# Adjacency ring of the routing stage in a dead buffer, with five pieces and the up weights loaded earlier

**Profiler page.** One profiled execution on the slowest core, in us unless ns is written; L12 is line 12 of the kernel. 1 busy time (PEld: TensorE's weight loads), 2 busy tenths in 40 slices (PEclk: granted clock), 3 DMA queues, 4 the chain that ended last, 5 costly groups with the idle time before them and its releaser, 6 DMA issues. The chain is left out here.

```text
span 1068.3 us, 23789 instructions
## 1 busy us (share of the span) xinstructions
PE 985.4 (92%) x6968; PEld 872.4 (82%) x6968; DVE 765.8 (72%) x2087; ACT 666.6 (62%) x1437; POOL 528.5 (49%) x545
## 2 busy tenths in 40 slices
PE   4999999999999968999999986888799999999997
PEld 3988998899988844677666775777699999899997
DVE  5777788777877647999999966989865554355553
ACT  4566555666566348988889834886555554455553
POOL 5233323333333207877778735466775445244445
PEclk9999999999999998999999997997899999999999
DMA  5311122111310032333333306962566542433330
GB/s 187 96 54 51 50 68 80 49 49 49 98 39 0 1 85 64 87 73 80 79 80 65 55 1 209 278 201 90 157 189 183 149 132 63 111 97 97 95 97 28
DMA packets 82555, 99.22 MB, mean 93 GB/s; under 512 B 9387, under 2 KB 68402, under 8 KB 82330
## 3 DMA queue, kind: packets, MB, share of 16 engines
q1 hardware_dynamic: 72842, 74.81, 26.4%
q0 software_dynamic: 8752, 21.25, 5.7%
q10 hardware_dynamic: 864, 1.97, 0.5%
HBM read 72.37 MB, written 27.02 MB: 93 GB/s over the span
## 5 line engine op out<-in xcount | busy, mean ns | idle before, releaser
L1869 DVE TENSOR_TENSOR x_tokens<-x_tokens,c_p_out 128x342 f32<-128x342 f32 x142 | 72.5, 511 | 56.4 <-ACT x_tokens L1668 54.0
L1596 POOL DMA_INDIRECT out<-x_tokens x71 | 68.9, 970 | 85.3 <-DVE x_tokens L1879 72.0
L1668 ACT ACTIVATE x_tokens<-c_p_agg 128x342 f32<-128x342 f32 x142 | 64.9, 457 | 70.5 <-PE c_p_agg L91 70.0
L1026 DVE SCALAR_TENSOR_TENSOR m_c<-m_p_x,m_vecs,m_c 128x506 f32<-128x506 f32 (+2 forms) x144 | 95.7, 735 | 5.7 <-ACT m_c L911 5.7
L1598 POOL DMA_INDIRECT sorted_scratch<-x_tokens x71 | 69.0, 972 | 59.7 <-DVE x_tokens L1879 48.6
L1565 POOL DMA_INDIRECT sorted_scratch<-rows,c_dest x64 | 66.2, 1035 | 37.4 <-DVE rows L1799 20.4
L1178 PE MATMUL m_p_zY<-m_xs,m_skip 128*64 128x256 f32 x240 | 65.7, 386 | 1.8 <-ACT m_zs L943 1.8
L1179 PE MATMUL m_p_zY<-m_W,m_xdt 128*64 128x256 f32 x240 | 64.9, 379 | 0.0
L2026 PE MATMUL c_p_log<-w,x_tokens 128*128 (+1 forms) x450 | 62.8, 275 | 0.0
L89 PE MATMUL c_p_agg<-w_hi,c_xT_hi 128*128 x142 | 57.7, 407 | 3.7 <-DVE c_xT_lo L1873 2.3
L1057 DVE TENSOR_TENSOR m_W<-m_dec,m_p_hG 128x1536 f32<-128x1536 f32 x32 | 54.6, 1747 | 6.0 <-ACT m_dec L962 3.4
(11 more groups left out here) (431 smaller groups left out, 3679.7 us busy)
## 6 DMA issues: line engine op xcount, KB each, us to landing
x_tokens<-sorted_scratch SPq DMA_DIRECT2D x142, 130.0 KB, 2.2
m_cum<-cum_scratch SPq DMA_DIRECT2D x16, 1024.0 KB, 7.8
g_adjT<-in_adjT SPq DMA_DIRECT2D x16, 512.0 KB, 4.0
g_adj<-in_adj SPq DMA_DIRECT2D x16, 512.0 KB, 5.1
c_adjT<-in_adjT SPq DMA_DIRECT2D x16, 512.0 KB, 6.4
x_tokens<-in_x SPq DMA_DIRECT2D x16, 256.0 KB, 5.1
sorted_scratch<-nothing SPq DMA_DIRECT2D x2, 1040.0 KB
sorted_scratch<-nothing SPq DMA_DIRECT2D x16, 130.0 KB
```

The lines of the kernel that those rows point to most:

```text
L1026: dve.scalar_tensor_tensor(out=out, in0=x, scalar=vecs[:, k * TAPS + tap:k * TAPS + tap + 1], in1=out, op0=ALU.mult, op1=ALU.add).then_inc ...
L1596: sent = pool.indirect_dma_start(out_dram, home, xg[:, b, RES:RES + P], None, bounds_check=NT * P - 1, oob_is_err=False)
L1668: act.activation(sl[:, i % 2], p_h1[i % 2][:, 0:HP], ACT.Silu).then_inc(q["sl_ready"], 1)
L1869: dve.tensor_tensor(g[:, i % D3], sl[:, i % 2], p_h3[i % 2][:, 0:HP], ALU.mult).then_inc(q["g_ready"], 1)
```

**Timings so far.**

- time, median of 3 runs: 1070.72 us (1070.24 to 1072.14)
- profiled execution, its time: 1070.33 us
- profiled execution, its span: 1068.3 us
- busy over the span: PE, VectorE (DVE), ScalarE (ACT): 92%, 72%, 62%
- mean granted clock of TensorE: 0.973
- third phase, first instruction: 644.17 us
- first product of the expert ticks: 753.08 us

**Reference program.**

```python
x = x + gnn0(layernorm(x), adj, ...)      # convolution, message passing, gated unit
x = x + mamba(layernorm(x), ...)          # scan in chunks of 128
x = x + gcn(layernorm(x), adj)            # graph convolution
x = x + moe(layernorm(x))                 # 8 experts of 341 hidden units, the best 2 for each token

def gcn(x, adj):
    d = (sum(adj, -1) + 1e-5) ** -0.5
    return einsum('bnm,bmo->bno', d[:, :, None] * adj * d[:, None, :], x @ weight) + bias

def moe(flat):
    probs = softmax(flat @ router_w.T); top2, idx = top_k(probs, 2); top2 /= sum(top2) + 1e-9
    h = silu(flat @ w1[e].T) * (flat @ w3[e].T)      # for each chosen expert e
    return sum(gate[e] * (h @ w2[e].T))
```

**Change tried.** The ring of `adjT`, `xs`, `aggT` and `xT2` no longer have buffers of their own in the third phase. They lie in `XT`, the turned tokens that the second phase reads, whose buffer now lives on. SyncE issues bias, GCN weight, router and five pieces of adjacency still in the second phase, the pieces once its last reads of `XT` are done. In the third phase it issues both raw up weights first; ScalarE makes their high parts in rounds 1 and 2, and VectorE their low parts in rounds 1 and 3.

```diff
 # second phase, SyncE
                 sp.dma_start(cum[:, s % 2], ...).then_inc(cum_in[s % 2], 16)
+            ahead.load_small(sp)
+            sp.wait_ge(q["z_done"], STEPS)
+            sp.wait_ge(q["y2_ready"], STEPS - 1)
+            for i in range(Ahead.ADJ):
+                ahead.load_adj(sp, i)
+class Ahead:
+    ADJ = 5
...
+        self.adj = XT[:, 0:self.ADJ * size].rearrange("p (b g h n) -> p b g h n", b=self.ADJ, g=G, h=2)
+        at = self.ADJ * size
+        self.xs = XT[:, at:at + 2 * S].rearrange("p (b t d) -> p b t d", b=2, t=T)
+        self.aggT = XT[:, at + 2 * S:at + 4 * S].rearrange("p (b s) -> p b s", b=2)
+        self.xT2 = XT[:, at + 4 * S:at + 6 * S].rearrange("p (b s) -> p b s", b=2)
+
+    def load_small(self, sp):
+        sp.dma_start(self.bias[:], spread(self.w["gcn_b"])).then_inc(self.bias_in, 16)
+        sp.dma_start(self.weight[:], self.w["gcn_w"]).then_inc(self.w_in, 16)
+        sp.dma_start(self.router[:], self.w["routerT"]).then_inc(self.w_in, 16)
+
+    def load_adj(self, sp, i):
+        sp.dma_start(self.adj[:, i % self.ADJ], ...).then_inc(self.adj_in[i % self.ADJ], 16)
 # third phase
-        adjT = sb("adjT", [P, ADJ, G, 2, N])
+        adjT, xs, aggT, xT2 = ahead.adj, ahead.xs, ahead.aggT, ahead.xT2
...
-        W_STEP = (STEPS, STEPS + 1)
+        W_STEP = (1, 2)
+        LOW_STEP = (1, 3)
 # SyncE
-            load(0)
-            sp.dma_start(bias[:], spread(w["gcn_b"])).then_inc(q["bias_in"], 16)
-            load(1)
-            for dst, src in ((weight[:], w["gcn_w"]), (router[:], w["routerT"])):
-                sp.dma_start(dst, src).then_inc(q["w_in"], 16)
+            for n in range(2):
+                sp.dma_start(raw[n], weights[n][0].rearrange("p (e h) -> p e h", e=EX)).then_inc(w_loaded[n], 16)
...
-            for i in range(2, STEPS):
+            for i in range(ADJ, STEPS):
                 need(sp, q["agg_done"], i - ADJ + 1)
-                load(i)
-                if i in (8, 9):
-                    sp.dma_start(raw[i - 8], ...).then_inc(w_loaded[i - 8], 16)
+                ahead.load_adj(sp, i)
 # GpSimd: the four memsets of the padding of w1 and w3 move from round 2 to the start
 # VectorE
             for i in range(FULL_LOOP - 1):
                 routing(i)
+                if i in LOW_STEP:
+                    low_part(LOW_STEP.index(i))
...
             addresses(due(FULL_LOOP - 1))
-            low_parts()
             tick(-2)
             tick(-1)
```

More of the change, by code:

```diff
@@ L747, in mamba_weights, with mamba_phase @@
     return {name: (ctx.enter_context(nc.sbuf_tensor("m_" + name, shape, F32)), src) for name, (shape, src) in shapes.items()}
-def mamba_phase(nc, w, next_weights, w_dt, per_row, X, XT, table, norm, inv, cum_dram, eye):
+def mamba_phase(nc, w, next_weights, w_dt, per_row, X, XT, table, norm, inv, cum_dram, eye, ahead):
     SILU, DEC, W_LAG, Y_LAG, GATED, OUT, UPDATE = 1, 1, 2, 2, 3, 4, 5
@@ L1319, in expert_weights, with __init__, routed_phase @@
     return pair("w1", [P, EX, HP]), pair("w3", [P, EX, HP]), w2
-def routed_phase(nc, w, X, norm, dinv, rows, source, words, filled, pad_at, nothing, experts, adjT_dram, sorted_dram, out_dram, eye):
+class Ahead:
     ADJ = 5
+    def __init__(self, nc, ctx, w, XT):
+        self.w, self.adj_dram = w, w["adjT"]
+        self.bias, self.weight = (ctx.enter_context(nc.sbuf_tensor("a_" + name, [P, P], F32)) for name in ("bias", "weight"))
+        self.router = ctx.enter_context(nc.sbuf_tensor("a_router", [P, EX], F32))
+        self.bias_in, self.w_in = (nc.alloc_semaphore(name="a_" + name) for name in ("bias_in", "w_in"))
+        self.adj_in = [nc.alloc_semaphore(name=f"a_adj_in{p}") for p in range(self.ADJ)]
+        self.sems = [self.bias_in, self.w_in, *self.adj_in]
+        size = G * 2 * N
+        self.adj = XT[:, 0:self.ADJ * size].rearrange("p (b g h n) -> p b g h n", b=self.ADJ, g=G, h=2)
[8 more added lines that the diff above has]
+    def load_adj(self, sp, i):
+        sp.dma_start(self.adj[:, i % self.ADJ], self.adj_dram[i * G:(i + 1) * G].rearrange("g (a m) n -> m g a n", m=P)).then_inc(self.adj_in[i % self.ADJ], 16)
+def routed_phase(nc, w, X, norm, dinv, rows, source, words, filled, pad_at, nothing, experts, ahead, sorted_dram, out_dram, eye):
+    ADJ = Ahead.ADJ
     XS, AGG, OUT = 0, 1, 2
@@ L1352, in routed_phase @@
         sb, sem = ph.sb, ph.sem
-        weight, bias = sb("weight", [P, P]), sb("bias", [P, P])
-        router, rev = sb("router", [P, EX]), sb("rev", [P, EX])
+        ph.sems.extend(ahead.sems)
+        weight, bias, router = ahead.weight, ahead.bias, ahead.router
+        rev = sb("rev", [P, EX])
         before, ones = sb("before", [P, P]), sb("ones", [P, P])
@@ L1367, in routed_phase @@
         eps = sb("eps", [P, 1])
-        xs = sb("xs", [P, 2, T, P])
-        aggT = sb("aggT", [P, 2, S])
-        xT2 = sb("xT2", [P, 2, S])
         full = [P, TG, EX]
@@ L1418, in p_y @@
             return (p_log_bank if o < ONE_BANK or o % 2 == 0 else p_rank_bank)[:, 0:P]
-        names = ("w_in bias_in picks_in early cleared bases_in experts_in carried logs1_done rough1_done norm1_ready xs_by_dve stats2_done mv2_done logs_done rough_done "
+        names = ("picks_in early cleared bases_in experts_in carried logs1_done rough1_done norm1_ready xs_by_dve stats2_done mv2_done logs_done rough_done "
                  "scale_ready shift_ready xs_ready agg_done aggT_ready out_done biased updated "
@@ L1425, in routed_phase @@
         q = {s: sem(s) for s in names.split()}
-        adjT_in = [sem(f"adjT_in{p}") for p in range(ADJ)]
+        q["w_in"], q["bias_in"], adjT_in = ahead.w_in, ahead.bias_in, ahead.adj_in
         w_loaded = [sem(f"w_loaded{k}") for k in range(3)]
@@ L1479, in _ @@
         def _(sp):
-            def load(i):
-                sp.dma_start(adjT[:, i % ADJ], adjT_dram[i * G:(i + 1) * G].rearrange("g (a m) n -> m g a n", m=P)).then_inc(adjT_in[i % ADJ], 16)
-            load(0)
-            sp.dma_start(bias[:], spread(w["gcn_b"])).then_inc(q["bias_in"], 16)
-            load(1)
-            for dst, src in ((weight[:], w["gcn_w"]), (router[:], w["routerT"])):
-                sp.dma_start(dst, src).then_inc(q["w_in"], 16)
+            for n in range(2):
+                sp.dma_start(raw[n], weights[n][0].rearrange("p (e h) -> p e h", e=EX)).then_inc(w_loaded[n], 16)
             sp.dma_start(bases[:], spread(w["bases"])).then_inc(q["bases_in"], 16)
@@ L1492, in _ @@
             sp.dma_start(seg_look[:, 1], spread(w["segment_expert"])).then_inc(q["experts_in"], 16)
-            for i in range(2, STEPS):
+            for i in range(ADJ, STEPS):
                 need(sp, q["agg_done"], i - ADJ + 1)
-                load(i)
-                if i in (8, 9):
-                    sp.dma_start(raw[i - 8], weights[i - 8][0].rearrange("p (e h) -> p e h", e=EX)).then_inc(w_loaded[i - 8], 16)
+                ahead.load_adj(sp, i)
                 if i == 10:
@@ L1552, in _ @@
             pool.memset(eps[:], EPS).then_inc(q["early"], 1)
+            for part_ in (w1.hi, w1.lo, w3.hi, w3.lo):
+                pool.memset(part_[:, :, H:HP].bitcast(F32), 0.0).then_inc(q["w_hi"], 1)
             pool.memset(hot[:], 0.0).then_inc(q["cleared"], 1)
@@ L1578, in _ @@
                 if i == 2:
-                    for part_ in (w1.hi, w1.lo, w3.hi, w3.lo):
-                        pool.memset(part_[:, :, H:HP].bitcast(F32), 0.0).then_inc(q["w_hi"], 1)
                     pool.wait_ge(q["bases_in"], 16)
@@ L1851, in second_ends, with low_part @@
                 then(dve.tensor_tensor_scan(out=ends[:, 1], data0=ones[:, 0:EX], data1=tiles[:, 1], initial=0.0, op0=ALU.mult, op1=ALU.add))
[L1853 to L1856, removed]
+            def low_part(n):
+                dst = weights[n][1]
+                dve.wait_ge(q["w_hi"], 4 + n + 1)
+                dve.tensor_tensor(dst.lo[:, :, 0:H], raw[n], dst.hi[:, :, 0:H].bitcast(F32), ALU.subtract).then_inc(q["w_split"], 1)
             def tick(i):
@@ L2071, in build @@
         x_dram = ins["x"].rearrange("b (t p) d -> (b t) p d", p=P)
+        XT = ctx.enter_context(nc.sbuf_tensor("xT_all", [P, NT * P], F32))
+        ahead = Ahead(nc, ctx, ins, XT)
         with ExitStack() as table_ctx:
-            XT = table_ctx.enter_context(nc.sbuf_tensor("xT_all", [P, NT * P], F32))
             w_dt = table_ctx.enter_context(nc.sbuf_tensor("w_dt", [P, DT_ROWS - HEADS + DT_ROWS], F32))
@@ L2078, in build @@
             weights = mamba_weights(nc, table_ctx, ins)
-            mamba_phase(nc, ins, weights, w_dt, per_row, X, XT, table, norm, inv, scratch["cum"], eye)
+            mamba_phase(nc, ins, weights, w_dt, per_row, X, XT, table, norm, inv, scratch["cum"], eye, ahead)
         pad_at = ctx.enter_context(nc.sbuf_tensor("pad_at", [P, TOPK * EX], I32))
@@ L2087, in build @@
         sorted_dram = (scratch["sorted0"], scratch["sorted1"])
```

(2 more changed lines are left out.)

**Predicted.** The prediction took VectorE to set the pace from 661.07 to 746.10 us. 3.4 us lost in the first rounds less 0.9 gained at the end made 2.5 us slower: 1073.0 us, range 1069.0 to 1076.0.

**Effect.** Slower: a run takes 0.92% more time than it did.

| | before | after |
|---|---|---|
| time, median of 3 runs | 1070.72 us | 1081.3 us (1080.53 to 1083.57) |
| ratio, 95% interval | | 1.0092 (1.0074 to 1.011) |
| span of the profiled execution | 1068.3 us | 1079.2 us |

VectorE's first scaling of tokens in the third phase starts at 647.44 us before and at 647.59 after. From there the two traces are laid side by side by marks that both have. All marks count from that first scaling; the last column is the difference.

What follows compares the result with a forecast made beforehand.

Steps and rivals of the forecast that it cites:

- The wait for the ring goes: Third piece of adjacency: the change removes VectorE's 2.85 us wait for PE, which idled 2.29 us, but adds other work.
- ScalarE is done with the first weight at 654.1 us: Round 1: weight issued at about 644.6, 7 us to land, about 2.5 us for ScalarE's copy.
- From there 12.5 us of VectorE's work, to 666.6 us, 3.4 us lost: First rounds: two low parts, scalings, small operations and two updates on VectorE; the next round had begun at 663.16.
- Nothing more is lost in the later rounds: Routing rounds behind the first ones: no term in the sum; VectorE was said to have no later idle time.
- Of the 5.90 us that leave VectorE at the end only 0.9 are exposed: Ahead of the first tick: the second gathered tile is copied only at 751.14, VectorE was free at 752.0; 0.9 us gained.
- ScalarE's two late copies give nothing back when they go: End of the routing: the copies, 5.0 us, stand beside a VectorE that never waited for them; gain nothing.
- The ticks go on as before: Expert ticks: no term in the sum, so neither loss nor gain was counted there.
- a rival outcome: Weight lands in 4 us, PE's low-clock rounds shorten about 2 us: 0.4 lost, 2.9 gained, 1068.2 us; faster, chance 0.15.

Runs made afterwards that it cites:

- the early ring alone: The changed kernel with the up weights loaded and split late, as before; ring in the dead buffer and five early pieces stay: 1070.88 us, ratio 0.9995 (0.9974 to 1.0015).

**Why the prediction was wrong.**

The main cause of the 0.92% is that VectorE's two low parts of the up weights now stand in rounds 1 and 3 of the routing, where they also hold up GpSimd's adds of the bias and push these into VectorE's next scalings of tokens. With the low parts alone put back ahead of the first tick, and ring, weight transfers and ScalarE's copies left early, the ratio was 1.0002 (0.998 to 1.0025), and the last address of the routing loop came 9.0 us earlier behind the first scaling (97.52 against 106.52). I forecast the right sign, 1073.0 us (1069.0 to 1076.0), and the kernel took 1081.3: 2.5 us lost were forecast, 10.6 measured. In the traces 5.2 us are lost up to the fifth scaling, 2.5 in the later rounds, 2.7 in the first ticks and 1.3 behind them, and 1.0 is won ahead of the ticks.

- **The wait for the ring goes.** Right. PE's third product had waited 2.29 us for its piece; with the early ring alone it did not wait at all and the trace ended 2.7 us sooner behind the first scaling. In the changed kernel the same product waits 3.85 us for VectorE, so nothing of this is left to see.
- **ScalarE is done with the first weight at 654.1 us.** Near: at 653.42. The transfer took 6.6 us, not 7.
- **From there 12.5 us of VectorE's work, to 666.6 us, 3.4 us lost.** This step failed. I had added up VectorE's operations from its first low part to the next scaling of tokens. The list was right, but they took 15.1 us (653.46 to 668.54): I gave each pair of scalings 0.8 us, and the pair behind the first low part took 2.51. The wait for PE ahead of the second update, 1.23 us, was missing too. In the kernel before, the same pair had taken anything from 0.57 to 1.62 us in its first rounds, and I did not ask why. The fifth scaling began at 668.54, 5.2 us later than before when both are counted from the first scaling.
- **Nothing more is lost in the later rounds.** The sum had no term for them. Wrong: another 2.5 us. The scalings behind the second low part took 2.51 us as well, and PE, idle for 4.71 us, came back at the lower level of its clock (granted clock 0.50) and took 3.75 us for a product that takes 1.97 at the upper level, so that VectorE waited 1.25 and 0.42 us more. What I missed in both steps is GpSimd. Its adds of the bias wait while a low part runs and then hold up VectorE's scalings. With the adds moved beside VectorE's updates, the low parts still early, the scalings behind the low parts took 0.60 us, the last address came 4.5 us sooner, and 3.3 us of loss remained at that mark, close to the 3.4 that I had added up without the collisions; the kernel's ratio was 1.0028 (1.0006 to 1.005).
- **Of the 5.90 us that leave VectorE at the end only 0.9 are exposed.** Right: from the last address to the first gate it took 10.11 us before and 9.10 after. The low parts had covered a path of load, transpose and copy that does not need them. The chain of waits alone shows 5.8 us of the low parts as critical; the second path, 0.9 us shorter, is seen only when the other engines are followed.
- **ScalarE's two late copies give nothing back when they go.** No run tests this by itself. With the copies moved early and the low parts left late, the last address came 1.3 us later than with both left late (97.52 against 96.20), so no gain shows.
- **The ticks go on as before.** This was in the sum without being said, and it failed: 2.7 us were lost between the first and the sixth gate. PE now starts the products of the first two ticks 4.2 us behind the last address (6.9 before), at 758.31, and then idles 3.82 us for VectorE's count (1.53 before); PE's products of the next two ticks ran with the clock at its lower level of 1.2 GHz for nearly all of their 4.8 us; at the upper level they take 2.7. With 12 products of no use in that wait, the stretch took 12.52 us with a granted clock of 1.00, instead of 15.26 with 0.78. I had named a faster start of the ticks as a gain of a rival outcome; it worked the other way.

How much of the 2.7 us belongs to the change is not quite settled, with one trace for each kernel. In the three kernels with early low parts and no such products PE idled 3.50 to 3.86 us at that point; its clock had risen to the upper level ahead of the idle time and was at the lower one behind it, and the stretch took 15.26, 14.91 and 13.82 us. The three with late low parts idled 1.50 to 1.71 us. Two of them had the upper level behind it (12.52 and 12.59 us for the stretch). The third took 13.85 us, but its clock had not fallen: it had not yet risen, and the granted clock was 0.50 on both sides of the idle time. So no trace shows a fall in the short idle time, and yet a kernel with late low parts can lose 1.3 of the 2.7 us too. The last 1.3 us, behind the sixth gate, were not looked into; that stretch took between 299.3 and 301.3 us in the seven traces, so they are within what differs between kernels that were not changed there.

**What to carry to other kernels.**

Idle time of an engine is not free room: before work is moved into it, ask what stands behind it in that engine's queue, and which operations of other engines will be pushed together by it. Where the row of an operation shows more than one duration, find out what ran beside the long ones before the short one goes into a sum. And when the critical path holds a big block, look for the path that ends just before it; what the block hides is what its removal will expose.

**What the runs showed of the hardware that was not expected.**

An add of GpSimd with two operands in SBUF (128x512, 1.25 us) and certain operations of VectorE with their tensors in SBUF exclude each other, at every size seen. A VectorE operation of 128x4 elements took 1.13 and 1.19 us beside such adds and 0.16 without; two scalings of 128x128 took 2.51 us behind a low part and 0.56 to 0.60 without adds beside them. VectorE's update with one operand in PSUM kept 1.11 to 1.13 us and its statistics 0.86 beside the same adds. It works both ways: two adds took 4.06 us in place of 2.50 where a low part ran, while the low part itself kept its 3.00; in another trace a low part that began inside an add took 3.39 us in place of 2.97. The Trainium skill, in SBUF — State Buffer, section "SBUF: two separate sides", describes the port pair that the two engines share as "an exclusive lock, not a bandwidth split", held for a whole instruction. The traces agree: the held operations end within 0.1 us of the end of an add, as at 671.05 us beside 670.97 in the changed kernel, and at 667.41 beside 667.38 with the adds held until the next tokens were scaled.

PE's clock was at its lower level behind idle times of 3.5 to 4.7 us, which costs more than the wait itself: behind an idle time of 4.71 us one product in the routing rounds took 1.8 us longer (3.75 against 1.97). The Trainium skill, in TensorE: Matmul & The Clock Gate, Part 1, ties the clock to how busy PE has been lately. The kernel with 12 products of no use in an idle time of PE agrees: the granted clock between the first and the sixth gate was 1.00 where it was 0.78.
